# Two graph layers over a 5120 x 5120 adjacency: 24 instead of 20 row blocks ranked in the first pass, with a scan over pairs of columns

## What was changed

- 24 row blocks are ranked in the first pass, 16 are only multiplied, and four column chunks instead of five make ranks. The bytes of the last four ranked row blocks go out to HBM (`row_spill`) and come back in the last stage.
- The first pass is a loop of eight bodies with five row blocks each, ranked and not ranked in turn (three of five ranked), with a ring of five tiles, the fifth in the memory of `t`.
- The host puts the even nodes of each block of 128 in front of the odd ones. The mask is written as two planes, even and odd columns; one scan of 1280 elements counts pairs of columns. The first tile of a row block is turned from count and mask, as before; for the second tile VectorE multiplies both mask planes by the count and only this product is turned.
- The products that turn have weights of 64 columns and write the lower or upper 64 partitions, two side by side, and they stand between pairs of the products with `e_now` (`INSERT`).
- ScalarE copies `t` from PSUM instead of VectorE, and issues the stores of ranks. The first four column tiles are loaded as the ring comes free. 16 matmuls whose result nothing reads stand at the start of TensorE. The 30 early units are spread over six chunks as 6, 6, 3, 5, 5, 5.

Of the functions that stand in the listing above, most of the lines taken away are left out here.

```diff
+RANKED = 6
...
+BODIES = 8
+SCANNED = 3
+BODY_ROWS = 5
+BODY_TILES = 2 * BODY_ROWS
+A_RING = 5
+ROWS = RANKED * CHUNK // P
+SCAN_TILES = 2 * ROWS
+SPILL_ROW = RESIDENT * CHUNK // P
+SINGLE = (False, True)
+PAIRED = WIDE // 2
+ODD_0 = WIDE + 2
+SCAN_0 = 2 * ODD_0
+SLOT = (0, WIDE, 2 * WIDE, SCAN_0 + WIDE + 4)
+INSERT = {0: (-2,) * 3, 1: (-2,) * 2, 2: (-1,) * 2, 3: (-1,) * 2, 4: (-1,), 7: (0,) * 2, 8: (0,) * 2, 9: (0,),
+          10: (1,) * 2, 11: (1,) * 2, 12: (1,), 15: (2,), 16: (2,), 17: (2,), 18: (2,), 19: (2,), 20: (3,) * 2,
+          21: (3,) * 2, 22: (3,)}
...
+COUNT_0 = -float(MAX_NEIGH + 1)
+FULL = CHUNKS - RANKED
...
-EARLY = (((0, 4), (0, 5), (0, 6), (1, 4), (1, 5), (1, 6)), ((0, 7), (1, 7), (2, 4), (2, 5), (2, 6), (2, 7)),
...
-EARLY_BEFORE = (0, 1, 3, 4, 6, 7)
...
+EARLY = (((0, (0, 5)), (1, (0, 6)), (3, (1, 5)), (4, (1, 6)), (6, (2, 5)), (7, (2, 6))),
+         ((0, (3, 5)), (1, (3, 6)), (3, (4, 5)), (4, (4, 6)), (6, (0, 7)), (7, (1, 7))),
+         ((1, (2, 7)), (3, (3, 7)), (6, (4, 7))),
+         tuple(zip((0, 2, 3, 5, 6), ((jc, 0) for jc in range(RESIDENT)))),
+         tuple(zip((0, 2, 3, 5, 6), ((jc, 1) for jc in range(RESIDENT)))),
+         tuple(zip((0, 2, 3, 5, 6), ((jc, 2) for jc in range(RESIDENT)))))
+LATE = ((0, 3), (1, 3), (2, 3), (3, 3), (4, 3), (5, 5), (5, 6), (5, 7), (0, 4), (1, 4), (2, 4), (3, 4), (4, 4), (5, 4))
+EARLY_AT = [(FULL + k, g) for k, chunk in enumerate(EARLY) for g, _ in chunk]
...
+    row_spill = nc.dram_tensor("row_spill", [ROWS - SPILL_ROW, 2, P, WIDE // 4], F32, kind="Internal").ap()
...
+        two = halves[:, 0:2 * ODD_0].rearrange("p (two x) -> p two x", two=2)
+        def a_slot(i):
+            return adj[:, i, :] if i < RING else t[:, :, :].rearrange("p b d -> p (b d)")
...
+            load_tile(rows_flat, 0, 0)
...
+            for s in range(1, RING):
                 load_tile(rows_flat, s * TILE, s)
...
+            sp.wait_ge(xw_turned, CHUNKS // 2)
+            load_tile(rows_flat, RING * TILE, RING)
+            for n in range(A_RING, A_TILES):
+                body, j = (n - A_RING) // BODY_TILES, (n - A_RING) % BODY_TILES
+                sp.wait_ge(tiles_used, n - A_RING + 1)
+                if j % 4 < 2:
+                    sp.wait_ge(row_masks, 2 * SCANNED * body + j // 4 * 2 + j % 4 + 1)
+                load_tile(rows_flat, n * TILE, n % A_RING)
+            for g in range(RING):
+                j = g + A_RING
+                sp.wait_ge(tiles_used, BODY_TILES * (BODIES - 1) + j + 1)
+                if j % 4 < 2:
+                    sp.wait_ge(row_masks, 2 * SCANNED * (BODIES - 1) + j // 4 * 2 + j % 4 + 1)
+                load_tile(cols_flat, g * TILE, g)
...
+            def row_of(body, r):
+                return SCANNED * body + r // 2 if r % 2 == 0 else ROWS + (BODY_ROWS - SCANNED) * body + r // 2
...
+            with pool.Fori(1, BODIES) as body:
+                for r in range(BODY_ROWS):
+                    pool.wait_ge(tiles_used, BODY_TILES * body + 2 * (r + 1) - BODY_TILES)
                     nc.gpsimd.tensor_copy(
...
+                        e_now[:, r, :].unsqueeze(1), e_all[:, bass.ds(row_of(body, r), 1), :]
                     ).then_inc(e_staged, 1)
...
+            for _ in range(WARM):
+                nc.tensor.matmul(bank(Z_BANK), minus_ident[:, :], shift[:, :].to_broadcast([P, CHUNK]),
+                                 start=True, stop=True)
...
+            def tile_times_e(body, j, first, final, inserts):
+                r, half = j // 2, j % 2
+                if half == 0:
+                    pe.wait_ge(e_staged, BODY_ROWS * body + r + 1)
+                pe.wait_ge(adj_in[j % A_RING], 16 * (2 * body + j // A_RING + 1))
+                for k in range(UNIT):
+                    c = half * UNIT + k
+                    low_row = c % 2 * D
+                    last = nc.tensor.matmul(
+                        bank(c // 2)[low_row:low_row + D, :], e_now[:, r, :],
+                        a_slot(j % A_RING)[:, k * CHUNK:(k + 1) * CHUNK],
+                        start=first and r == 0, stop=final and r == BODY_ROWS - 1, skip_group_check=True)
+                    if k == UNIT - 1:
+                        last.then_inc(tiles_used, 1)
+                    if c % 2:
+                        for m, n in inserts.get(UNIT * r + c // 2, ()):
+                            turn_rows(body, m, n, first and m == 0)
+            def turn_rows(body, i, n, first=False, last_tile=False):
+                m, half = 2 * SCANNED * body + i, i % 2
                 if n == 0:
...
+                    pe.wait_ge(row_counts, m + 1)
+                if first and n == 0:
+                    pe.wait_ge(e_step, E_STEPS0 + 3 * (CHUNKS // 2))
+                    pe.wait_ge(consts_made, CONSTS)
+                if not (first and n < 3):
+                    pe.wait_ge(row_bytes, TURNS * m + n - 2)
                 for b in range(TURNED):
...
-                    nc.tensor.matmul(to, halves[:, 2 + half, cols], minus_ident[:, :], start=True, stop=False)
-                    last = nc.tensor.matmul(to, halves[:, half, cols], big_ident[:, :], start=False, stop=True)
+                    cols = PAIRED * half + D * (TURNED * n + b)
+                    to = bank(turn_bank(i, n, last_tile))[:, b * P:(b + 1) * P]
+                    if not SINGLE[half]:
+                        for lo, hi in COLUMNS:
+                            nc.tensor.matmul(to[lo:hi, :], halves[:, SCAN_0 + cols:SCAN_0 + cols + D],
+                                             minus_ident[:, :], start=True, stop=False)
+                    for upper, (lo, hi) in enumerate(COLUMNS):
+                        last = nc.tensor.matmul(to[lo:hi, :], two[:, upper, cols:cols + D],
+                                                (minus_ident if SINGLE[half] else big_ident)[:, :],
+                                                start=SINGLE[half], stop=True)
                 last.then_inc(rows_turned, 1)
...
+            def body_a(body, first, final):
+                inserts = turns_by(INSERT, first)
                 if final:
...
+                    for at, more in turns_by(INSERT_LAST, False).items():
+                        inserts.setdefault(at, []).extend((m, n) for m, n in more if m == 4)
+                for j in range(BODY_TILES):
+                    tile_times_e(body, j, first, final, inserts)
+            body_a(0, True, False)
+            with pe.Fori(1, BODIES - 1) as body:
+                body_a(body, False, False)
+            body_a(BODIES - 1, False, True)
+            for n in range(len([m for at in INSERT_LAST.values() for m in at if m == 4]), TURNS):
+                turn_rows(BODIES - 1, 4, n)
...
+            def spill_row(m):
+                act.wait_ge(row_bytes, TURNS * (m + 1))
+                nc.scalar.dma_start(row_flat[m // 2 - SPILL_ROW, m % 2, :, :], stage[:, m % 2, :].bitcast(F32))\
+                    .then_inc(row_spilled, 16)
+            def write_row_byte(body, i, n, row=None, last_tile=False):
+                m, half = 2 * SCANNED * body + i, i % 2
+                act.wait_ge(rows_turned, TURNS * m + n + 1)
+                at = half * TURNS + n
+                if row is not None:
+                    to = w_bytes[:, bass.ds(row * (BLOCKS * P) + at * CHUNK, CHUNK)]
+                else:
+                    to = stage[:, half, n * CHUNK:(n + 1) * CHUNK]
+                    if n == 0 and m >= 2 * SPILL_ROW + 2:
+                        act.wait_ge(row_spilled, 16 * (m - 2 * SPILL_ROW - 1))
+                nc.scalar.activation(to, bank(turn_bank(i, n, last_tile)), ACT.Relu, bias=odd[:, int(SINGLE[half]):int(SINGLE[half]) + 1])\
+                    .then_inc(row_bytes, 1)
+                if row is None and n == 0 and m > 2 * SPILL_ROW:
+                    spill_row(m - 1)
+            def write_row_bytes(body, tiles):
+                for i in tiles:
+                    for n in range(TURNS):
+                        write_row_byte(body, i, n, SCANNED * body + i // 2)
+            act.wait_ge(halves_filled, 8)
+            write_row_bytes(0, range(4))
+            with act.Fori(1, BODIES - 1) as body:
+                write_row_bytes(body, range(-2, 4))
+            for i in range(-2, 5):
                 for n in range(TURNS):
...
+                    write_row_byte(BODIES - 1, i, n)
...
+            act.wait_ge(row_masks, SCAN_TILES)
+            for k in range(CHUNKS // 2):
+                act.wait_ge(t_turned, k + 1)
+                nc.scalar.activation(
+                    t[:, 2 * k * PER_CHUNK:(2 * k + 2) * PER_CHUNK, :].rearrange("p (h q) d -> p h q d", h=2),
+                    bank(k).rearrange("p (q h d) -> p h q d", q=PER_CHUNK, h=2), ACT.Copy).then_inc(t_made, 1)
...
+            def spill(s, g):
+                act.wait_ge(ranks_out, (s * UNITS + g + 1) * RANKS)
+                size = P * WIDE // 4
+                at = (s * UNITS + g) * size
+                place = (g + 2) % len(stages)
```

(112 more changed lines are left out.)

224 lines of the change are left out of this document (101 added, 123 removed).

## The program it belongs to

```python
# x: 5120 x 64, adj: 5120 x 5120 float32, about 0.16% of it not zero
e = ...                            # x plus a small per-node product with W_u or W_i
h = adj @ (adj.T @ e)              # layer 0: adj is needed by rows, then by columns
x = layernorm(x + layernorm0(h) + x)
mask = (adj != 0)                  # layer 1: weights by the rank of each non-zero in its row
rank = cumsum(mask, axis=1)
deg = rank[:, -1:]
k = minimum(deg, 100)
pos = rank - (deg - k)
w = mask * where(pos > 0, 0.5 ** (k - pos), 0)
x = layernorm(x + w @ (x @ weight) + bias)
```

## The kernel as it stood

| stage | us from start | TensorE busy | VectorE busy | ScalarE busy | DMA share |
|---|---|---|---|---|---|
| first pass, steady part | 120 to 180 | 59.99 of 60 | 59.69 | 20.99 | 0.94 |
| turn of `t` between the passes | 302.4 to 310.6 | 6.87 of 8.21 | 5.92 | 6.56 | 0.96 |
| a column chunk with ranks | 383.6 to 420.0 | 36.20 of 36.40 | 19.27 | 26.26 | 0.99 |
| a column chunk without ranks | 527.5 to 555.1 | 27.60 of 27.60 | 12.38 | 7.87 | 0.98 |
| after the last tile | 640.0 to 733.9 | 85.13 of 93.90 | 68.84 | 63.36 | 0.38 |

### Its profile

One profiled execution on the slowest core, in us unless ns is written; L12 is line 12 of the kernel. 1 busy time (PEld: TensorE's weight loads), 2 busy tenths in 40 slices (PEclk: granted clock), 3 DMA queues, 4 the chain that ended last, 5 costly groups with the idle time before them and its releaser, 6 DMA issues.

```text
span 733.9 us, 17504 instructions
## 1 busy us (share of the span) xinstructions
PE 712.4 (97%) x6720; PEld 382.1 (52%) x6720; DVE 515.6 (70%) x468; ACT 352.8 (48%) x711; POOL 142.3 (19%) x58
## 2 busy tenths in 40 slices
PE   5999999999999999899999999999999999999996
PEld 2445545555555555555656565654444444455553
DVE  1999999999999999823646464555245245478784
ACT  2124334334334243577777777774214215377773
POOL 1245446555455454000000000000000000000000
PEclk9999999999999999999999999999999999999999
DMA  8799899899899899789999999999999999554601
GB/s 275 297 383 397 352 389 390 355 385 393 352 388 392 352 386 383 288 290 343 343 352 343 361 365 349 332 356 382 403 362 377 381 383 382 202 217 146 209 5 71
DMA packets 35364, 240.59 MB, mean 328 GB/s; under 512 B 3904, under 2 KB 4224, under 8 KB 14464
## 3 DMA queue, kind: packets, MB, share of 16 engines
q1 hardware_dynamic: 35328, 240.06, 85.8%
HBM read 225.63 MB, written 14.42 MB: 327 GB/s over the span
## 4 chain that ended last, share of the span: by engine, by line
PE 67%; DMA 15%; issue 8%; DVE 8%; ACT 1%; SPq 0%; DVEq 0%
PE psum L542 24%; PE psum L517 16%; DMA adj<-adj_rows 15%; PE psum L583 7%; PE psum L427 6%; PE psum L587 6%; DVE halves L784 3%; DVE halves L792 2%; PE psum L445 2%; PE psum L446 2%; PE psum L411 1%; DMA w_bytes<-x_cols 1%; PE psum L486 1%; PE psum L495 1%; DVE halves L855 1%
## 5 line engine op out<-in xcount | busy, mean ns | idle before, releaser
L792 DVE TENSOR_TENSOR_SCAN halves<-halves 128x2560 bf16<-128x2560 bf16 x40 | 220.9, 5521 | 1.4
L542 PE MATMUL psum<-adj,t 128*64 128x256 f32 (+1 forms) x1280 | 211.2, 433 | 0.8 <-ACT hT L679 0.8
L645 ACT ACTIVATE w_bytes<-psum 128x512 f32 (+1 forms) x200 | 102.2, 609 | 182.0 <-PE psum L446 182.0
L427 PE MATMUL psum<-adj,e_now 128*64 128x512 f32 x800 | 184.1, 600 | 1.2 <-DMA adj<-adj_rows 1.2
L386 POOL COPY e_now<-hi_mid 128x64 f32 x38 | 139.0, 3659 | 128.6 <-PE psum L427 128.6
L863 DVE TENSOR_SCALAR halves<-adj 128x2560 bf16<-128x2560 f32 x40 | 59.6, 1493 | 85.6 <-DMA adj<-adj_cols 56.5
L427 PEld LDWEIGHTS psum<-adj,e_now 128*64 128x64 f32 x800 | 60.8, 137 | 95.0 <-issue 84.9
L542 PEld LDWEIGHTS psum<-adj,t 128*64 128x64 f32 x1280 | 82.9, 137 | 52.5 <-issue 46.1
L587 PE MATMUL psum<-halves,rank_w 128*64 128x256 bf16 x800 | 106.0, 273 | 0.0
L583 PE MATMUL psum<-halves,rest_w 128*64 128x256 bf16 x780 | 104.1, 284 | 0.0
L517 PE MATMUL psum<-halves,hi_mid 128*64 128x512 bf16 x800 | 100.2, 380 | 1.6 <-DVE halves L855 1.5
(11 more groups left out here) (78 smaller groups left out, 408.1 us busy)
## 6 DMA issues: line engine op xcount, KB each, us to landing
adj<-adj_rows SPq DMA_DIRECT2D x80, 1280.0 KB, 8.0
adj<-adj_cols SPq DMA_DIRECT2D x80, 1280.0 KB, 8.2
adj<-w_spill SPq DMA_DIRECT2D x10, 1280.0 KB, 6.2
w_spill<-stage SPq DMA_DIRECT2D x20, 320.0 KB, 8.7
w_spill<-hi_mid SPq DMA_DIRECT2D x20, 320.0 KB, 8.9
w_bytes<-x_cols SPq DMA_DIRECT2D x2, 640.0 KB, 7.2
X<-x_rows SPq DMA_DIRECT2D x1, 1280.0 KB, 9.6
out_rows<-X SPq DMA_DIRECT2D x1, 1152.0 KB, 4.2
```

Of the source, the lines that this page charges most:

```text
L427: last = nc.tensor.matmul(bank(c // 2)[low_row:low_row + D, :], e_now[:, i, :], adj[:, s, k * CHUNK:(k + 1) * CHUNK], start=first and i == ...
L542: last = nc.tensor.matmul(bank(H_BANK)[upper * D:(upper + 1) * D, c0:c1], t[:, UNIT * g + b, :], adj[:, g % RING, b * CHUNK + c0:b * CHUNK ...
L645: nc.scalar.activation(w_bytes[:, bass.ds(pair * (BLOCKS * P) + at * CHUNK, CHUNK)], bank(turn_bank(at)), ACT.Relu).then_inc(row_bytes, 1)
L792: nc.vector.tensor_tensor_scan(halves[:, 2 + half, :], halves[:, half, :], halves[:, half, :], before, ALU.add, ALU.max).then_inc(row_coun ...
```

## Forecast, written ahead of the run

TensorE and the transfers were to set the first pass at a little over 33 us a body. From 736.3 us: 6 less (10 gained, about 4 given back), 8.8 less in the second pass, 1 more: 722.5 us, range 713 to 750.

## Measured

Change in run time: -3.2%.

The changed kernel takes 714.15 us (median of 4 runs, 709.74 to 715.53) where the kernel before takes 736.08 us (735.58 to 736.91): ratio 0.9679, 95% interval 0.9633 to 0.9724. 722.5 us had been forecast. The profiled execution took 713.57 us, its span is 711.6 us, against 735.56 and 733.9 us before.

The account below looks back on a forecast made before the run.

Parts of the forecast that it names:

- What bounded the first pass before: First pass, kernel before: TensorE at 6.9 us and VectorE at 7.0 us need the same time for a row block.
- VectorE after: First pass, changed kernel: six masks, six half-length scans and three multiplies take VectorE 29.8 us a body.
- The price of a side-by-side pair: First pass, TensorE: a pair takes what one turning product took, about 60 ns, so 180 pairs take 10.8 us.
- the way to a slower kernel: First pass: if a pair takes 106 ns, a body needs 41.4 us and the kernel 782 us; chance of slower 0.23.
- The sum for a body: First pass, TensorE: five times 4.45 us of products plus 180 side-by-side pairs, 22.3 + 10.8 = 33.1 us.
- The limit by the transfers: First pass: at a full share the transfers of a body need 0.94 x 34.6 = 32.5 us.
- The second pass: One chunk with ranks, 36.4 us, becomes one without, 27.6 us: 8.8 us less; the units only move.
- What is given back: Stores of the four extra row blocks and the fixed places of the turns give back about 4 us.
- the tile turned in the first chunk: Second pass, first column chunk: the tile turned inside it costs about 1 us.
- the eight bodies: First pass: each body some 1.3 us shorter than 34.6 us, 10 us less for eight.

## Looking back

### Why the forecast got the direction right and the size wrong

**The main cause.** The kernel is 22 us faster because TensorE, which sets the pace of both passes after the change, has less to do, and because VectorE's scan over pairs of columns no longer keeps it from going faster. In the first pass five row blocks (one body of the loop) take 31.9 instead of 34.6 us. In the second pass the ranks of one chunk are gone, which is worth 19.8 us there before losses. Turning the second tile from count and mask again, as the first, puts 60 product pairs into each body: it then takes 34.9 us and the whole kernel 735.6 us, though VectorE and the transfers have less to do in the same time, so TensorE sets the first pass. That this total equals the kernel before is a coincidence: the end of the first column chunk moved by 19.8 us. With 6 of the 16 products left out of each unit that runs between the column tiles, the chunks with six units took 3.2 us less, which is the time of those products, so TensorE sets them too. No run puts the long scan back into the changed kernel. By the durations in the kernel before, 1.47 us for a mask and 5.52 us for a scan, six of each would need 42 us a body, an estimate.

**What bounded the first pass before: held, in part.** The forecast said that TensorE and VectorE need the same time for a row block, 6.9 and 7.0 us. Making only the turning products of the kernel before side by side left it at 736.6 us (ratio 0.9998), with VectorE busy for 59.7 of 60 us. So VectorE was the one that held. That TensorE had to be eased too is seen in the run of 34.9 us a body, with the short scan and the 60 pairs put back.

**VectorE after: held.** 29.8 us a body had been forecast, with the multiply taken as dear as a mask; 30.1 us were measured, and the scan of 1280 elements took 2.85 us against 5.52 us for 2560.

**The price of a side-by-side pair: held, slightly too dear.** The forecast took 60 ns, and named a pair at 106 ns, the length of one load of 64 columns of weights, as the way to a slower kernel. Single products of full width in the timeline before, and pairs after the change:

```profile
124.28 0.22 PE L445 MATMUL psum<-minus_ident,halves 128*128 128x128 bf16 x1
124.34 0.22 PE L446 MATMUL psum<-big_ident,halves 128*128 128x128 bf16 x1
124.39 0.22 PE L445 MATMUL psum<-minus_ident,halves 128*128 128x128 bf16 x1
```

```profile
235.89 0.23 PE L526 MATMUL psum<-minus_ident,halves 128*64 128x128 bf16 x2
235.94 0.23 PE L529 MATMUL psum<-big_ident,halves 128*64 128x128 bf16 x2
236.00 0.23 PE L526 MATMUL psum<-minus_ident,halves 128*64 128x128 bf16 x2
```

Each row after the change is a pair, and they start 55 ns apart, as single products of full width did before. The Trainium skill ("TensorE: Matmul & The Clock Gate", Wait — 56ns, not 53.3ns?) gives 55.6 ns for back-to-back products with 128 moving columns at 2.4 GHz, and the trace agrees. The Trainium skill's rule that column tiling switches off the fast weight load ("TensorEngine Tiling (Array Packing)", Restrictions) did not come to cost anything here: no run shows whether that load was off, but the 55 ns show that no time was lost.

**The sum for a body: mis-sized.** 33.1 us were forecast on TensorE; it is 31.8. The products with `e_now` were put at 4.45 us a row block, from rows in which bursts (groups of turning products) of another form stand between them. In one form throughout they take 2.58 us for 12 matmuls, 4.3 us a row block: 5 x 4.3 + 180 x 0.055 = 31.4 us. What had been missed is the change of form itself, between weights of 64 columns (the products with `e_now`) and of 128 columns (the turning products before). With each pair replaced by one turning product of full width, and their number and place otherwise kept, a body took 36.4 us, 4.5 us more for 19 bursts, 0.24 us each. The timeline before shows the same as 0.15 us going into a burst and 0.09 us coming out, and with only the turning products of the kernel before made side by side the 4.45 us fell to 4.30. The Trainium skill states that changing the tiling mode drains TensorE ("TensorEngine Tiling (Array Packing)", Key Properties); the 0.24 us agree with that, though no run shows the drain itself.

**The limit by the transfers: wrong, though it changed the sum little.** The forecast scaled the DMA share, 0.94 x 34.6 = 32.5 us a body. After the change a body is shorter than that, at a share of 1.00 and 413 GB/s, while before a column chunk with ranks showed 0.99 at 359 GB/s. With part of the products of the units left out, the column chunks came down to about 24.6 us at 422 GB/s, and there TensorE waited for tiles. That is where this kernel meets its transfers; the share reads nearly full well below it.

**The second pass: failed.** The forecast took the gain as one chunk with ranks less one chunk without, 36.4 - 27.6 = 8.8 us, though it said itself that the units only move. The chunk of 27.6 us holds 6 units of 1.68 us, and the 30 units stay 30: they only spread over six chunks. The price of the added chunk is 17.6 us, the 27.6 us without its units, and a chunk with ranks takes 37.5 us between its ends (the 36.4 us were a window shorter than a chunk), so the gain is about 19.8 us. The chunks show it: 27.9 and 27.6 us with six units, 26.0 us with five. With 6 of 16 products of each such unit left out, chunks of six units fell to 24.7 and 24.4 us. The one with three units took 23.9 us where TensorE needs about 22.7. Of the 1.2 us lost there, 0.8 are TensorE's wait for ScalarE's copy of `h` at the start of that chunk, where no unit stands ahead of its first tile (total, times, longest):

```profile
PE psum L633 <- ACT hT L806: 0.8, 1, 0.8
```

**What is given back: under-estimated, the term furthest off.** 4 us were forecast for the stores of row bytes and the fixed places of the turns, and 1 us for the tile turned in the first chunk. The forecast named no wait for a buffer. The last body alone took 8 us more than the others, TensorE stood for 2.8 us more before the turn of `t`, and the first chunk took 3.3 us longer than the next. With four instead of two buffers for these bytes, each with its own semaphore, the kernel took 701.4 us, 12.7 us less: the waits for a buffer, not the bytes, had cost them. The start costs another 2.9 us: the first products start at 10.4 instead of 7.5 us, as they wait for `xT`, the node features by columns. The changed kernel issues the first tile of the matrix ahead of `xT`, and the two transfers of `xT` land 9.7 us after their issue instead of 7.2. That this order is the cause was not tested.

So the eight bodies were put at 10 us less and gave 22.2 (8 x 2.78), the second pass was put at 8.8 us less and gave 19.8, and the losses were put at 5 us and were 19.6: 2.9 at the start, 7.8 more than before in the first pass outside its steady bodies, 2.5 at the turn of `t`, 5.2 in the chunks with ranks and 1.2 in the chunk with three units. Each of the three terms was off by 11 to 15 us. Two of these errors go one way and the third the other, so that only 8 us remain: that the total came as near as it did is luck.

### What to carry to other kernels

When one stage replaces another and the work units between stages are conserved, price both without the units that merely move; the time of a stage that holds units charges the added stage for work that was already paid for. Where two engines are level, expect nothing from easing one, and check a DMA share near 1 against the rate in GB/s before taking it for a limit. Count the changes between weights of 64 and of 128 columns on TensorE, 0.24 us a burst here, and give every new store on a critical chain enough buffers that the next tile need not wait for the last one to land.

### What the runs showed of the hardware beyond that

The clock at the start of TensorE's work differs between executions of the same instructions. In the changed kernel 16 matmuls whose result nothing reads run from 2.1 to 8.1 us, TensorE then waits for `xT`, and the first products with the layer-0 weights follow. In the profiled execution of the changed kernel:

```profile
10.45 3.68 PE L481 MATMUL psum<-w_bytes,low 64*64 64x512 f32 x8 [2.31 <-DMA w_bytes<-x_cols]
```

and in that of the kernel with turning products of full width, whose start is the same:

```profile
10.39 1.93 PE L481 MATMUL psum<-w_bytes,low 64*64 64x512 f32 x8 [2.58 <-DMA w_bytes<-x_cols]
```

The granted clock from 15 to 20 us reads 0.50 (1.2 GHz) in the first and 1.00 (2.4 GHz) in the second, and the first product with `e_now` starts at 24.8 against 20.1 us. In the kernel with the second tile turned from count and mask, which starts the same way, the eight matmuls took 1.93 us too, but the clock then read 0.50 from 15 to 25 us, and the first product with `e_now` came at 23.7 us. So the clock at the start is worth up to 4.7 us. That would be most of the spread of the changed kernel's runs (709.7 to 715.5 us) and fits their mean clocks, 0.987 in the run at 709.74 us and 0.977 to 0.980 in the others; the fast one has no trace to show it. What decides the clock there stays open. The kernel before takes 3.68 us for the same eight matmuls while its clock record reads 1.00, so at the start of this program the durations tell more than the record. The clock also falls within the stall of the last body of the first pass: from 262 to 270 us, where TensorE waits 6.1 us for a buffer, it reads 0.78 on average, from 270 to 280 us 0.84, and a matmul that takes 0.60 us elsewhere takes 1.06 us behind it. So that stall cost more than its length.
